# An eleventh pair met with the batch on the partitions, a budget for ScalarE's batch sums, and a new order of tiles

## The diff under test

Pairs 11, 14 and 16 leave the fold list and 12 and 15 enter it, so that eleven pairs instead of ten go by batch tiles: per quarter 68 fold, 44 batch and 15 own tiles (127 tiles, still 195 slots) instead of 70, 40 and 15. The order of tiles is written out anew (the string stands twice in the file; the second counts, and is the one below). The fixed four batch sums of ScalarE behind every slot become as many as a running budget allows, which grows with slots and groups and shrinks with copies and sums. `bprod` has five buffers instead of three, `b_out` three instead of two, `mult` nine instead of ten. The stores are issued in one list sorted by their slot.

```diff
-MULT = 10
+MULT = 9
-BPROD = 3
+BPROD = 5
+BOUTS = 3
-REDUCE = 4
+SLOT_ROOM = 15
+COPY = 17
+MOST = 24
-STORE_SUMS = 34
+STORE_SUMS = 36
-FOLD_PAIRS = [5, 8, 11, 14, 16, 18]
+FOLD_PAIRS = [5, 8, 12, 15, 18]
-KINDS = ("FFFbFFbbFFoFbFFbboFFbFFobFbFFbFFFbobFFFbFobFbFFbFFbFobFFbFboFFFbb"
-         "FoFbFFbFbFFobFFbbFboFFFFbobFFFbFFbFbobFFFFbobFFFFbFFFFbFbFoo")
+KINDS = ("FFFbFbbFFFobFbFFbobFFbFFoFbFFbbFFFbobFFbFbboFbFFFoFFbFFbFFbbobFbF"
+         "FFoFbFFbFFbbFbobFFbFboFbFbFFobFFFFFFbbbobFbFbFFoFFbbFFFFbFbFoo")
...
-            edge = 0
+            edge, room = 0, 0
...
                     out_sums(k)
+                    room += 2 * SLOT_ROOM - COPY
                 elif k in SPILLED_SLOTS:
                     spill_slot(SPILLED_SLOTS.index(k))
+                    room -= COPY
                 if what != "sums":
-                    for _ in range(REDUCE):
-                        if edge < 16 * len(BATCH_TILES) and LAST_SLOT[BATCH_TILES[edge // 16]] + BEHIND <= k:
-                            reduce_edge(edge // 16, edge % 16)
-                            edge += 1
+                    room = min(room + SLOT_ROOM, MOST)
+                    while room >= 4 and edge < 16 * len(BATCH_TILES) and LAST_SLOT[BATCH_TILES[edge // 16]] + BEHIND <= k:
+                        reduce_edge(edge // 16, edge % 16)
+                        edge += 1
+                        room -= 4
...
+            stores = [(SUMS_SLOT[g] + STORE_SUMS, "sums", g) for g in range(NGROUPS)]
+            stores += [(LAST_SLOT[BATCH_TILES[NB * n + NB - 1]] + STORE_BATCH, "batch", n)
+                       for n in range(CHUNKS * len(BATCH_PAIRS))]
+            stores.sort(key=lambda store: store[0])
```

More of the change, by code:

```diff
@@ L49 @@
 OUTS = 3
+BOUTS = 3
 SPILL = 2
-REDUCE = 4
+SLOT_ROOM = 15
+COPY = 17
+MOST = 24
 BEHIND = 5
-STORE_SUMS = 34
+STORE_SUMS = 36
 STORE_BATCH = 44
-FOLD_PAIRS = [5, 8, 11, 14, 16, 18]
+FOLD_PAIRS = [5, 8, 12, 15, 18]
 BATCH_PAIRS = [a for a in range(4, N // 2) if a not in FOLD_PAIRS]
 NB = CH // P
-KINDS = ("FFFbFFbbFFoFbFFbboFFbFFobFbFFbFFFbobFFFbFobFbFFbFFbFobFFbFboFFFbb"
-         "FoFbFFbFbFFobFFbbFboFFFFbobFFFbFFbFbobFFFFbobFFFFbFFFFbFbFoo")
+KINDS = ("FFFbbFFbFFobFFFbbobFbFFFobFFFbFbFbFobFFFbboFbFbFFoFFbFFbFFbboFbFF"
+         "bboFFFFbbFbFboFbFbFFobFFbbFobFFFbFboFFFbFbFFFoFbFbFbFbFFbFbFoo")
+KINDS = ("FFFbFbbFFFobFbFFbobFFbFFoFbFFbbFFFbobFFbFbboFbFFFoFFbFFbFFbbobFbF"
+         "FFoFbFFbFFbbFbobFFbFboFbFbFFobFFFFFFbbbobFbFbFFoFFbbFFFFbFbFoo")
 def chunk_tiles():
@@ L182, in build @@
         bprod = sb("bprod", [P, BPROD, 2, CH])
-        b_out = sb("b_out", [P, 2, NB, 16])
+        b_out = sb("b_out", [P, BOUTS, NB, 16])
         spill = sb("spill", [P, SPILL, 2, CH])
@@ L210, in build @@
         sums_out = sem("sums_out")
-        b_stored = [sem(f"b_stored{i}") for i in range(2)]
+        b_stored = [sem(f"b_stored{i}") for i in range(BOUTS)]
         stored = [sem(f"stored{i}") for i in range(OUTS)]
@@ L430, in reduce_edge @@
                     act.wait_ge(prod_ready, BY_DVE[LAST_SLOT[j] + 1])
-                    if b == 0 and n >= 2:
-                        act.wait_ge(b_stored[n % 2], 16 * (n // 2))
+                    if b == 0 and n >= BOUTS:
+                        act.wait_ge(b_stored[n % BOUTS], 16 * (n // BOUTS))
                 products = bprod[:, i % BPROD, e // 8, e % 8 * E:e % 8 * E + E]
-                act.activation(products, products, ACT.Copy, accum_out=b_out[:, n % 2, b, e:e + 1]).then_inc(reduced, 1)
+                act.activation(products, products, ACT.Copy, accum_out=b_out[:, n % BOUTS, b, e:e + 1]).then_inc(reduced, 1)
             act.dma_start(moving[:, 0, :], xv[0, PAIRS[0]]).then_inc(moving_ready[0], 16)
             act.dma_start(mult[:, 0, 1, :], xm[0, 0, :, 1, :]).then_inc(mult_ready[0], 16)
-            edge = 0
+            edge, room = 0, 0
             for p, (what, k) in enumerate(ORDER):
@@ L515, in store_batch, with store @@
                 sp.wait_ge(reduced, 16 * NB * (n + 1))
-                sp.dma_start(out_b[n], b_out[:, n % 2, :, :].rearrange("p b e -> p (b e)")).then_inc(b_stored[n % 2], 16)
+                sp.dma_start(out_b[n], b_out[:, n % BOUTS, :, :].rearrange("p b e -> p (b e)")).then_inc(b_stored[n % BOUTS], 16)
+            def store(what, n):
+                if what == "sums":
+                    store_sums(n)
+                else:
+                    store_batch(n)
             sp.dma_start(wT[:, 0, 0:2 * P], w[0, :, 0:2 * P]).then_inc(w_first, 16)
             seen = set()
-            g, n_b = 0, 0
+            stores = [(SUMS_SLOT[g] + STORE_SUMS, "sums", g) for g in range(NGROUPS)]
+            stores += [(LAST_SLOT[BATCH_TILES[NB * n + NB - 1]] + STORE_BATCH, "batch", n)
+                       for n in range(CHUNKS * len(BATCH_PAIRS))]
+            stores.sort(key=lambda store: store[0])
             for j, (ch, (kind, a, b)) in enumerate(ALL):
[L522 to L527, removed]
+                while stores and stores[0][0] <= FIRST_SLOT[j]:
+                    store(*stores.pop(0)[1:])
                 for pair in pairs_of((kind, a, b)):
@@ L545, in _ @@
                     load_own(ch, a, b)
[L546 to L554, removed]
+            for _, what, n in stores:
+                store(what, n)
             for i in range(OUTS):
                 sp.wait_ge(stored[i], 16 * ((NGROUPS - 1 - i) // OUTS + 1))
-            for i in range(2):
-                sp.wait_ge(b_stored[i], 16 * (len(BATCH_TILES) // NB // 2))
+            for i in range(BOUTS):
+                sp.wait_ge(b_stored[i], 16 * ((CHUNKS * len(BATCH_PAIRS) - 1 - i) // BOUTS + 1))
 def kernel(r_inputs, L0_rec_param):
```

## The computation

```python
# inputs (2048, 40, 64), param (64, 780, 64), all float32
p = inputs[:, rowidx]          # first node of each edge
q = inputs[:, colidx]          # second node of each edge
out = jnp.einsum('bie,fie,bif->bi', p, param, q)
return out[:, None, :]
```

## The kernel as it stood

| what | before |
|---|---|
| median of 3 runs | 841.93 us (841.08 to 842.31) |
| the profiled execution's own time | 843.96 us |
| its span | 842.2 us |
| TensorE busy (PE) | 834.0 us, 99% |
| VectorE busy (DVE) | 821.4 us, 98% |
| GpSimd busy (POOL) | 794.6 us, 94% |
| ScalarE busy (ACT) | 750.3 us, 89% |
| the chain that ended last | PE 97% |

### One profiled run, no edit

The page is one execution under the profiler, slowest core; times in us unless marked ns, Lnnn a source line. Parts: engine busy times, 40 slices in busy tenths (PEclk is TensorE's granted clock), DMA queues, the critical chain, the costliest instruction groups (busy, mean ns, idle before and its releaser), DMA issues.

```text
span 842.2 us, 38584 instructions
## 1 busy us (share of the span) xinstructions
PE 834.0 (99%) x15208; PEld 324.7 (39%) x15208; DVE 821.4 (98%) x731; ACT 750.3 (89%) x5264; POOL 794.6 (94%) x342
## 2 busy tenths in 40 slices
PE   8999999999999999999999999999999999999997
PEld 3333343333333333333343335443334543543332
DVE  6999999999999999999999999999999999999996
ACT  2899999995799999999679999999967999999996
POOL 5999999999999999999999999999989998999996
PEclk9999999999999999999999999999999999999999
DMA  9955349288655553938855655474984665455612
GB/s 344 351 176 177 133 155 327 88 296 282 251 186 176 183 198 132 321 106 289 283 197 195 205 204 197 143 254 138 324 280 176 202 227 210 139 198 179 215 78 94
DMA packets 69733, 174.99 MB, mean 208 GB/s; under 512 B 12848, under 2 KB 13104, under 8 KB 69552
## 3 DMA queue, kind: packets, MB, share of 16 engines
q1 hardware_dynamic: 69264, 172.00, 58.8%
q10 hardware_dynamic: 288, 0.52, 0.2%
HBM read 126.62 MB, written 45.88 MB: 205 GB/s over the span
## 4 chain that ended last, share of the span: by engine, by line
PE 97%; DMA 1%; issue 1%; DVE 1%; POOLq 0%; POOL 0%; SPq 0%; ACT 0%; DVEq 0%
PE ps L273 63%; PE ps L311 18%; PE ps L285 16%; DMA moving<-xv 1%; DVE high L363 0%; POOLq L167 0%; POOL low L408 0%; ACT o_blk L423 0%; DVE low L363 0%; DVE bprod L363 0%; SPq L539 0%; SPq L472 0%; SPq L518 0%; DVEq L362 0%
## 5 line engine op out<-in xcount | busy, mean ns | idle before, releaser
L408 POOL TENSOR_TENSOR low<-low,high 128x1024 f32<-128x1024 f32 x280 | 661.2, 2394 | 41.1 <-DVE high L363 39.5
L434 ACT ACTIVATE bprod<-bprod 128x64 f32<-128x64 f32 x2560 | 612.9, 247 | 12.6 <-DVE bprod L363 12.6
L273 PE MATMUL ps<-moving,wT 64*32 64x512 f32 x9920 | 587.3, 590 | 1.3 <-DMA moving<-xv 1.0
L434 ACT ACTIVATION_READ_ACCUMULATOR bprod<-bprod 128x1 f32 x2560 | 495.9, 194 | 0.0
L363 DVE TENSOR_TENSOR low<-ps,mult 128x1024 f32<-128x1024 f32 x280 | 340.4, 1216 | 11.7 <-PE ps L273 11.5
L363 DVE TENSOR_TENSOR high<-ps,mult 128x1024 f32<-128x1024 f32 x280 | 340.2, 1215 | 0.3 <-PE ps L273 0.3
L273 PEld LDWEIGHTS ps<-moving,wT 64*32 64x32 f32 x9920 | 215.9, 106 | 322.5 <-issue 201.9
L363 DVE TENSOR_TENSOR bprod<-ps,x_nat 128x1024 f32<-128x1024 f32 x160 | 192.6, 1216 | 1.3 <-PE ps L285 1.0
L285 PE MATMUL ps<-wB,moving 64*32 64x512 f32 x2560 | 176.8, 590 | 0.1
L311 PE MATMUL ps<-low,pick 64*32 64x512 f32 x2720 | 171.4, 592 | 1.7 <-POOL low L408 0.9
L423 ACT ACTIVATE o_blk<-ps 128x1024 f32<-128x1024 f32 x85 | 86.8, 1021 | 63.2 <-PE ps L311 62.0
(11 more groups left out here) (6 smaller groups left out, 0.6 us busy)
## 6 DMA issues: line engine op xcount, KB each, us to landing
out<-o_blk SPq DMA_DIRECT2D x85, 512.0 KB, 6.3
wT<-w SPq DMA_DIRECT2D x123, 320.0 KB, 6.1
xo<-xd SPq DMA_DIRECT2D x60, 512.0 KB, 6.2
moving<-xv SPq DMA_DIRECT2D x79, 256.0 KB, 7.0
mult<-xm SPq DMA_DIRECT2D x35, 512.0 KB, 7.8
wB<-wb SPq DMA_DIRECT2D x40, 256.0 KB, 2.8
x_nat<-xn SPq DMA_DIRECT2D x16, 256.0 KB, 4.6
out_b<-b_out SPq DMA_DIRECT2D x40, 32.0 KB, 3.0
```

Of the source, the lines that this page charges most:

```text
L273: mm = pe.matmul(ps_slot(v)[c:c + 32, u, :], wT[rows, g % WSLOTS, col:col + 32], moving_of(ch, pairs[u])[rows, :], start=True, stop=True)
L408: pool.tensor_tensor(low_of(j), low_of(j), high[:, FOLDS[j] % HIGH, :, :], ALU.add).then_inc(fold_ready, 1)
L434: act.activation(products, products, ACT.Copy, accum_out=b_out[:, n % 2, b, e:e + 1]).then_inc(reduced, 1)
```

## Timing with the edit

Change in run time: +0.68%.

The kernel after takes 847.79 us (median of 4 runs, 847.55 to 847.82) where the kernel before takes 842.12 us in the same runs: a ratio of 1.0068, 95% interval 1.0051 to 1.0086. It is 5.7 us slower. The spans of the two profiled executions differ by less, 845.6 to 842.2 us, because that of the kernel before was a long one (843.96 us where its median is 842); the one after lies on its median.

The account below looks back on a forecast made before the run. VectorE (816 us of products, 20.6 us idle) and TensorE (834 us busy) were taken to bound the kernel almost equally; TensorE's saved 3.5 us, about half lost again to late ScalarE copies, gave 839.8 us, between 835 and 847 us.

Parts of the forecast that it names:

- some 20 us of slack: ScalarE, whole run: around 20 us said to remain after the added sums, with some 12 us at the start before the first batch product.
- its 60 us more: ScalarE: 256 more batch sums of 0.236 us each, 60 us, less two copies.
- 809 us of work: ScalarE's forecast busy time after the change, up from 750 us.
- the strongest way to the slower side: ScalarE falls behind, copies free ring positions late, TensorE then VectorE wait, sums remain at the end: 847 us; slower 0.30.
- Its 847 us: Time given for the strongest slower way: about one VectorE step lost in each of six dense places.
- TensorE's 3.5 us: TensorE loses two groups of sums, four units, 3.5 us; at most that returns from VectorE's mid-run idle time, about half lost again.
- The 8 us of idle time: VectorE's idle time between the first 14 us and last 22 us, nearly all before products waiting for TensorE's slots.
- VectorE's 722 products at 1.13 us, 816 us: VectorE's bound, whole run: a product every 1.13 us, about 816 us, said to stay unchanged.
- the second bound: TensorE, said to bound the kernel almost equally with VectorE: busy 834 us, 950 units of about 0.88 us.
- 20.6 us of idle time: VectorE's idle time before the change: 6.4 us in the first 14 us, 6.2 us in the last 22 us, 8 us between.
- 839.8 us: The predicted time of the kernel after, between 835 and 847 us; chances 0.50 faster, 0.20 same, 0.30 slower.
- five buffers for batch products: Batch product buffers: said to take away no wait that the profile rows show.

## Afterwards

### Why the prediction was wrong

**ScalarE has some 20 us of slack, so its 60 us more fit in: this step failed.** Its first half came out: 809 us of work were forecast and 811.2 us measured, and ScalarE's waiting for groups of sums was mostly filled, as expected (62.0 us to 15.3 us). The slack was there too, but could not be used. Of the 31.1 us that ScalarE was idle up to its last copy, 13.5 us passed before its first batch sum and 15.3 us in 28 waits for groups of sums; in each of those at least 10 sums whose products were made stood behind the waiting copy in ScalarE's program. The prediction compared totals over the whole span, but what counts at the end is how many sums are still to do when the last products are made. In the kernel after 33 batch sums of 0.238 us and the last copy stand behind VectorE's last product, 8.8 us of ScalarE alone, and the copy of the last group starts 5.6 us after TensorE has finished it. That backlog is the main cause of the 5.7 us: with the last 32 sums given to VectorE, which is idle by then, and nothing else changed, the kernel took 841.80 us, 1.0006 times the kernel before instead of 1.0068 times.

**Copies come late and TensorE and VectorE wait: the prediction named this as part of the strongest way to the slower side, and it hardly happened.** TensorE's weight loads waited for ScalarE's copies 8.0 us in pieces of at most 0.3 us, against 4.9 us before, and VectorE's idle time between 14 and 820 us did not grow (6.5 us against 8.0 us). The other half of that same way, a backlog of batch sums at the end, is what happened. Its 847 us is near the measured 847.79 us by luck: that time had been worked out from VectorE's steps in the middle, and the backlog itself was not priced, though it is a count of sums times 0.238 us.

**TensorE's 3.5 us come back by about half: the runs do not bear this out either.** With the backlog taken away as above, the kernel with eleven pairs took 841.80 us; with ten pairs in the old order and the same budget and buffers it took 841.99 us, on the same chip. Two groups of sums fewer brought nothing that these runs can measure. VectorE's idle time between 14 and 820 us was 5.7 us and 6.4 us in those two. The 8 us of idle time that the forecast rested on came from an execution 2 us longer than the median, so part of it may not have been typical. VectorE's 722 products at 1.13 us, 816 us, filled most of the 825.6 us from the start of its first product to that of its last in the kernel after, as forecast, and the runs do not show TensorE as the second bound that its busy share of 99% suggested. The Trainium skill, in "Perfetto Trace Analysis", section "Identifying the Most-Contended Engine", says that the matmul busy share is not a good measure of how close TensorE is to its peak, and names the matmul FLOPs done against the peak (MFU) and the share of weight loads to go by instead. The trace agrees as far as it goes: matmuls are busy for 99% and 98% of the two spans, weight loads for 39% and 37%, and the removed matmuls did not shorten the run.

**The sums of the forecast.** VectorE's 816 us and its 20.6 us of idle time make 836.6 us, not the span of 842.2 us; the idle time had been reckoned against its busy time of 821.4 us, so some 5 us stood in no term. And half of 3.5 us off the 841.93 us of before gives 840.2 us, not 839.8 us. Neither explains the miss.

**Budget, buffers and sorted stores.** The forecast that five buffers for batch products take away no visible wait holds: with them, the budget and the new stores, but the ten pairs and the order of before, the kernel took 841.99 us, 1.0007 times the kernel before (0.9997 to 1.0017). That the budget spreads the sums matters: with its cap at 96 instead of 24, so that up to 24 sums instead of 6 may go out behind one slot, the kernel took 925.54 us.

### What to carry to other kernels

Slack of an engine cannot be read from its total alone: look where in the run it lies and whether the engine's program has work ready there, count what it still has to do when the engine that sets the pace is done, and price that. When work is moved to an engine that then fills 96% of the span, leave that engine the least in the last stretch, or hand its last pieces to an engine that has finished; here the second took away 5.2 of the 5.7 us. Where one engine, in the order of its program, both frees a ring and does bulk work, dole the bulk work out between the copies; here the saved-up bursts cost another 78 us by the ratios.

### What had not been expected of the hardware

One VectorE reduction sums the 16 stretches of a whole batch tile, 128 x 1024 float32, in about 1.17 us (two took 2.35 us); ScalarE needs 16 sums of 0.238 us, 3.8 us, for the same. Each of these sums shows as two instructions, an ACTIVATE of 0.24 us and an accumulator read of 0.19 us, which overlap, and the next sum begins 0.24 us after the one before it. And bursts of such sums before copies turned a 0.7% loss into one of 10%, with as many instructions of each engine, ScalarE's in another order.
